# Moving sixteen row gathers behind the last message scatter and leaving three instead of seven fix tiles for the end of a graph layer kernel

## The chip, the cores and the metric

The kernel runs on one core of one Trainium2 chip. The metric is the device time of one execution in microseconds (us), as the median over several executions. Five engines work side by side: TensorE (PE, matmul; PEld is its weight load), VectorE (DVE), ScalarE (ACT), GpSimd (POOL) and SyncE (SP). In this kernel SP starts the plain transfers and POOL the indirect ones, whose row addresses come from a list (a gather reads such rows, a scatter writes them).

## The reference

A relational graph convolution with a residual and a layer norm, over 50,000 nodes of 256 features, 12,500 edges and 8 edge types; `dst` is sorted, and is drawn as 50,000 times the square of a uniform number.

```python
hx = jnp.einsum('ni,rio->rno', x, weight)
msg = hx[edge_type, src]
agg = jax.ops.segment_sum(msg, dst, num_segments=num_nodes)
node_repr = agg * jnp.asarray(ALPHA, x.dtype) ** 0.5
node_repr = node_repr + h_bias
loop_message = x @ loop_weight
node_repr = node_repr + loop_message * jnp.asarray(1.0 - ALPHA, x.dtype) ** 0.5
...
x = _layernorm(x + _L0_gnn_ref(edge_index, x, edge_type_8, L0_gnn_weight, L0_gnn_h_bias, L0_gnn_loop_weight), axis=-1)
```

## The kernel before

The nodes are cut into 98 blocks of 512 rows (the last is shorter), each of them two **mains** of 256 rows: 196 mains. A main is transposed on PE (L1144), split into a high and a low part on ACT (L1004) and DVE (L788), multiplied by the loop weight (L1167 adds the bias, L1176 twelve products), and its row statistics are taken on DVE (L795, L809). ACT scales it by the reciprocal deviation (`norm`, L1042), and SP stores the block into `out_rows` (`store_block`, L434). A row with no incoming edge is then done. For a row with edges the block holds the unscaled sum of x, loop product and bias, times a constant.

The edges, sorted by type, form 105 tiles of 128 **messages** in 53 pairs: POOL gathers their x rows (L562), PE multiplies them by the weight of their type, ACT moves the product (`move_message`, L1057), and POOL scatters it into the table `message_rows` in the order of `dst` (L569).

The 99 **fix tiles** end the work: tile i covers 127 consecutive edges. SP loads its message rows (`load_window`, L478), DVE builds a matrix of equal destinations (`same_keys`, L837), PE sums the messages of each destination (`fix`, L1201), ACT carries the last sum into the next tile (`carry`, L1065). POOL has meanwhile gathered the destinations' rows out of `out_rows` (`gather_fix`, L586); DVE adds the sum to them (`add_rows`, L844) and takes statistics (L849, L854, L861, L866), ACT normalizes (`fix_norm`, L1076), and POOL scatters the rows back (`scatter_fix`, L591). Gathers, statistics and scatters go by groups of four tiles; 16 tiles fit into `y_fix`. `add_rows` of a tile waits until all gathers of its group have landed. A gather may only read blocks that are stored; `blocks_for(i)` says how many must be, and `wait_stored` makes POOL wait for them. If a tile before `EARLY` had a destination at or above its `early_bound`, a repair loop behind everything else would do the rows again.

Nothing is scheduled by the hardware: every engine runs a hand-written list. `schedule` makes a list of **slots**, one per main or message pair, and each engine's loop over the slots says what it does in slot s for slots s-8 to s+4. Messages take the slots to 156, six pure mains follow, and from slot 165 to 248 (the fix stage) each slot holds a main and one or two fix tiles; `TAIL` tiles are left for slots behind the last main. On PE the first fix of a slot stands ahead of the slot's products and a second one behind them. A fix product waits until the rows of the tile two before it have been added (`f_summed`). ACT and DVE treat a block's normalization two to three slots behind it, SP stores it `STORE_LATE` = 6 slots behind it in its list.

Of the kernel before, what the change touches and what calls it, by code (L numbers as in the profile page):

```python
# [32 lines left out]
TAIL = 7  # L33
# [31 lines left out]
def gnn_layernorm_kernel(nc, x, src, dst, rel, weight, bias, loop_weight, out):  # L65
# [67 lines left out]
    EARLY_STEP = BROWS * (blocks_for(EARLY - 1) - blocks_for(AHEAD - 1)) // (EARLY - AHEAD)  # L133
    EARLY_ROW = min(BROWS * blocks_for(i) - EARLY_STEP * i for i in range(EARLY))

# [4 lines left out]
    with ExitStack() as ctx:  # L140
# [396 lines left out]
        def _(pool):  # L537
# [17 lines left out]
            pool.wait_ge(bound_made, 2)  # L555
            nc.gpsimd.affine_select(out=early_bound[:, :], in_=early_bound[:, :], compare_op=ALU.is_gt, fill=float(SKIP), base=EARLY,
# [47 lines left out]
            early_fix = 0  # L604
            for j in range(MPAIRS):
                if j + ROWS_RING < MPAIRS:
                    pool.wait_ge(turned, g_at[j] + 1)
                    gather(j + ROWS_RING)
                if j >= MPAIRS - 4:
                    if early_fix == 0:  # L610
                        pool.wait_ge(fix_lists_ready, 2)
                        pool.wait_ge(flags_ready, 2)
                        for i in range(2):
                            pool.wait_ge(late_stored[i], 16 * ((HELD - 1 - i) // 2 + 1))
                    for i in range(early_fix, early_fix + 2):
                        gather_fix(i)
                    early_fix += 2
                pool.wait_ge(message_moved, j + 1)
                scatter(j)
            assert early_fix == AHEAD  # L620
# [30 lines left out]
        def _(dve):  # L651
# [217 lines left out]
            def prepare_lists(k):  # L869
# [9 lines left out]
                if k == 1:  # L879
                    dve.wait_ge(keys_ready, 1)  # L880
                    dve.wait_ge(bound_made, 3)
# [415 lines left out]
```

## Time and profile before

| | us |
|---|---|
| median of 3 executions (753.68 to 757.34) | 756.22 |
| the profiled execution, its own time | 756.98 |
| its span, first to last instruction | 755.3 |
| fix stage, first to last bias product of a main | 450.5 to 703.3 |
| last POOL instruction of the tail ends | 744.1 |

The profiled execution is 0.76 us above the median, and 1.7 us of it lie outside the span. The share of busy time is a mean over stages with different limits; what a stage is worth is read from the waits in that stage. The granted clock of TensorE has two levels, 1.2 GHz (0.50) and 2.4 GHz (1.00); a mean between them is a stretch with both.

### The profile page before, as it was taken

What the parts mean: (1) busy time and instruction counts of PE and PEld (TensorE: products, weight loads), DVE (VectorE), ACT (ScalarE), POOL (GpSimd) and SP (SyncE); (2) the same over time, 40 slices, a digit from 0 to 9 for tenths busy, and PEclk for the clock granted to TensorE, in tenths of its full rate; (3) what the DMA queues carried; (4) which work ended last, traced back from release to release, by engine and by line L of the source; (5) the groups of instructions that cost most, each with busy time, mean ns of one, the idle gap of its engine ahead of it and who ended that gap; (6) DMA issues with size and microseconds to landing.
All of it is one profiled execution on the core that took longest, in us unless ns stands there. A gap on an engine that the chain in (4) does not pass through costs nothing. (4 is left out here: it accounts for less than half of the span.)

```text
span 755.3 us, 15565 instructions
## 1 busy us (share of the span) xinstructions
PE 633.6 (84%) x4470; PEld 566.6 (75%) x4470; DVE 553.4 (73%) x1843; ACT 484.2 (64%) x1150; POOL 466.0 (62%) x468
## 2 busy tenths in 40 slices
PE   1499999599999998999999999999899888988430
PEld 1378877588888898888989999878787786877310
DVE  4998654776676676767675679989989898889540
ACT  1857875256566666666766567778677777777620
POOL 6980000777777777777775740676776767676273
PEclk9999999799999999999999999999999999999855
DMA  4534455479888888988787589899999999996421
GB/s 146 175 103 131 158 167 169 122 266 335 290 283 300 304 297 307 310 297 289 275 283 223 178 294 291 256 314 319 331 326 297 328 316 331 314 329 211 155 92 41
DMA packets 71393, 187.92 MB, mean 249 GB/s; under 512 B 12890, under 2 KB 28672, under 8 KB 71311
## 3 DMA queue, kind: packets, MB, share of 16 engines
q1 hardware_dynamic: 51727, 139.68, 54.9%
q0 software_dynamic: 19584, 47.23, 19.0%
q8 instruction: 41, 0.67, 0.3%
q14 instruction: 41, 0.34, 0.2%
HBM read 107.60 MB, written 85.59 MB: 256 GB/s over the span
## 5 line engine op out<-in xcount | busy, mean ns | idle before, releaser
L788 DVE TENSOR_TENSOR xt_low<-xt_ps,xt_high 128x512 fp32r<-128x512 f32 x221 | 151.4, 685 | 91.3 <-ACT xt_high L1004 88.6
L1176 PE MATMUL y_ps<-w_high,xt_high 128*128 128x256 f32 x672 | 190.8, 284 | 0.0
L1176 PE MATMUL y_ps<-w_high,xt_low 128*128 128x256 f32 x672 | 190.5, 284 | 0.0
L1176 PE MATMUL y_ps<-w_low,xt_high 128*128 128x256 f32 x672 | 190.4, 283 | 0.0
L562 POOL DMA_INDIRECT gathered<-in_x,src_at x105 | 112.9, 1075 | 110.6 <-DVE edge_at L772 78.9
L1004 ACT ACTIVATE xt_high<-xt_ps 128x512 fp32r<-128x512 f32 x221 | 130.2, 589 | 40.0 <-PE xt_ps L1144 39.3
L591 POOL DMA_INDIRECT out_rows<-y_fix,fix_at x99 | 99.0, 1000 | 73.9 <-ACT y_fix L1076 51.0
L1042 ACT ACTIVATE y_out<-y_ps,rstd 128x256 f32<-128x256 f32 x336 | 138.9, 467 | 3.4 <-DVE rstd L826 3.2
L1144 PE MATMUL xt_ps<-ident,x_in 128*128 128x128 f32 (+1 forms) x784 | 118.8, 275 | 25.5 <-DMA x_in<-in_x 15.8
L1176 PEld LDWEIGHTS y_ps<-w_high,xt_low 128*128 128x128 f32 x672 | 128.6, 191 | 7.5
L569 POOL DMA_INDIRECT message_rows<-message_out,edge_at x105 | 106.2, 1012 | 43.3 <-issue 28.1
L1176 PEld LDWEIGHTS y_ps<-w_low,xt_high 128*128 128x128 f32 x672 | 129.2, 192 | 1.0
L1176 PEld LDWEIGHTS y_ps<-w_high,xt_high 128*128 128x128 f32 x672 | 129.0, 192 | 0.0
L586 POOL DMA_INDIRECT y_fix<-out_rows,fix_at x99 | 100.6, 1016 | 43.2 <-issue 42.5
L795 DVE BATCH_NORM_STATS2 stats<-y_ps 128x6 f32<-128x256 f32 x336 | 126.4, 418 | 0.0
L1144 PEld LDWEIGHTS xt_ps<-ident,x_in 128*128 128x128 f32 (+1 forms) x784 | 92.9, 142 | 28.5 <-issue 25.8
L1201 PE MATMUL y_ps<-message_in,same 128*128 128x256 f32 x198 | 66.7, 420 | 40.7 <-DVE y_fix L844 21.3
L1167 PE MATMUL y_ps<-bias_rows,ones_r 128*128 128x512 f32 x196 | 99.3, 506 | 0.9 <-ACT y_out L1042 0.7
L1028 ACT ACTIVATE std<-masked,eps 128x4 f32<-128x4 f32 x84 | 24.8, 295 | 93.8 <-DVE masked L812 92.0
L1176 PE MATMUL y_ps<-w_rel_low,xt_high 128*128 x212 | 65.1, 307 | 20.4 <-issue 14.2
L1201 PEld LDWEIGHTS y_ps<-message_in,same 128*128 128x128 f32 x198 | 30.9, 196 | 55.2 <-issue 54.6
L1076 ACT ACTIVATE y_fix<-y_fix,fix_shift,fix_rstd 128x256 f32<-128x256 f32 x99 | 53.5, 591 | 18.9 <-DVE fix_shift L866 18.9
(166 smaller groups left out, 1069.7 us busy)
## 6 DMA issues: line engine op xcount, KB each, us to landing
x_in<-in_x SPq DMA_DIRECT2D x97, 512.0 KB, 5.1
out_rows<-y_out SPq DMA_DIRECT2D x97, 512.0 KB
message_in<-message_rows SPq DMA_DIRECT2D x99, 128.0 KB
column_of<-out_rows SPq DMA_DIRECT2D x14, 512.0 KB
out_rows<-column_of SPq DMA_DIRECT2D x14, 512.0 KB, 3.9
keys<-key_table SPq DMA_DIRECT2D x12, 512.0 KB, 6.4
w_rel<-in_L_gnn_weight SPq DMA_DIRECT2D x1, 2048.0 KB, 13.5
gathered<-in_x,src_at POOLq DMA_INDIRECT x105, 4.5
```

The lines of the kernel that those rows point to most:

```text
L562: nc.gpsimd.indirect_dma_start(gathered[:, c % (2 * ROWS_RING), :], None, x, bass.IndirectOffsetOnAxis(ap=src_at[:, c:c + 1], axis=0), bou ...
L569: nc.gpsimd.indirect_dma_start(message_rows, bass.IndirectOffsetOnAxis(ap=edge_at[:, c:c + 1], axis=0), message_out[:, c % (2 * OUT_RING), ...
L586: nc.gpsimd.indirect_dma_start(y_fix[:, i % FIX_RING, :], None, out[0:rows, :], bass.IndirectOffsetOnAxis(ap=fix_at[:, i:i + 1], axis=0), ...
L591: nc.gpsimd.indirect_dma_start(out, bass.IndirectOffsetOnAxis(ap=fix_at[:, i:i + 1], axis=0), y_fix[:, i % FIX_RING, :], None, bounds_chec ...
L788: nc.vector.tensor_tensor(xt_low[:, q % XT_RING, :], xt_ps[q % 2][:, :], xt_high[:, q % XT_RING, :].bitcast(F32), ALU.subtract).then_inc(l ...
L795: last = nc.vector.bn_stats(stats[:, ln_slot(b), 2 * (m % 2) + t, :], product_tile(m_at[m], t))
L1004: nc.scalar.activation(to, xt_ps[q % 2][:, :], ACT.Copy).then_inc(copied, 1)
L1042: last = nc.scalar.activation(y_tile(m, t), product_tile(m_at[m], t), ACT.Copy, scale=rstd[:, ln_slot(b), i:i + 1])
L1144: last = nc.tensor.transpose(xt_ps[q % 2][:, at_column:at_column + parts], rows[t][:, k * P:(k + 1) * P], ident[0:parts, 0:parts])
L1167: nc.tensor.matmul(y_ps[bank[q]][:, :], ones_r[:, :], bias_rows[:, :], start=True, stop=False)
L1176: return nc.tensor.matmul(to, xt[:, at_row:at_row + P], w, start=start, stop=stop)
L1201: nc.tensor.matmul(f_tile(i), same[:, i % WINDOW_RING, :], message_in[:, i % WINDOW_RING, :], start=True, stop=True).then_inc(f_product, 1)
```

## The change

In POOL's list the first eight `gather_fix` no longer stand two by two ahead of the last four pairs' scatters; sixteen stand together behind the last scatter. `TAIL` falls from 7 to 3, so 96 instead of 92 fix tiles lie beside mains. A group at or past `LATE_LEAD` = 92 (tiles 92 to 95, and 96 to 98) is gathered after the scatter of two groups before it, not ahead of it; tiles 92 to 95 need 96 stored blocks (before: all 98). `early_bound` gets one more step.

```diff
-TAIL = 7
+TAIL = 3
...
-    AHEAD = 8
+    AHEAD = 16
+    LATE_LEAD = (FT - TAIL) // 4 * 4 - 4
...
-        s = g_at[MPAIRS - 4 + i // 2] - 5 if i < AHEAD else g_at[MPAIRS - 1] - 3 if i < AHEAD + 4 else f_at[4 * (i // 4) - 9] - 3
+        s = g_at[MPAIRS - 1] - 3 if i < AHEAD else f_at[4 * (i // 4) - 9] - 3 if i < LATE_LEAD else f_at[4 * (i // 4) - 2]
         return max(b + 1 for e, b in block_end.items() if e <= s)
 
     EARLY = (FT - TAIL) // 4 * 4
...
+            nc.gpsimd.affine_select(out=early_bound[:, :], in_=early_bound[:, :], compare_op=ALU.is_gt, fill=float(BROWS * blocks_for(LATE_LEAD)), base=LATE_LEAD,
+                                    pattern=[[0, 1]], channel_multiplier=-1).then_inc(bound_made, 1)
...
-                if j >= MPAIRS - 4:
-                    if early_fix == 0:
-                        pool.wait_ge(fix_lists_ready, 2)
-                        pool.wait_ge(flags_ready, 2)
-                        for i in range(2):
-                            pool.wait_ge(late_stored[i], 16 * ((HELD - 1 - i) // 2 + 1))
-                    for i in range(early_fix, early_fix + 2):
-                        gather_fix(i)
-                    early_fix += 2
                 pool.wait_ge(message_moved, j + 1)
                 scatter(j)
...
+            for i in range(AHEAD):
+                gather_fix(i)
             for n in range(FGROUPS):
-                for i in group_tiles(n + 2):
-                    if i == 4 * (n + 2) and n >= 2:
+                late = 4 * (n + 2) >= LATE_LEAD
+                if late:
+                    for i in group_tiles(n):
+                        pool.wait_ge(f_normed, i + 1)
+                        scatter_fix(i)
+                for i in group_tiles(n + 2) if n >= 2 else ():
+                    if i == 4 * (n + 2):
                         pool.wait_ge(fix_scattered[(n - 2) % 4], fix_gathers(n - 2))
                     gather_fix(i)
-                for i in group_tiles(n):
+                for i in () if late else group_tiles(n):
                     pool.wait_ge(f_normed, i + 1)
                     scatter_fix(i)
```

Two places show how the lists move. The first is POOL's list at the end of the messages, before: scatters of messages (L569), gathers (L586) and scatters (L591) of fix tiles.

```order
L569 DMA message_rows<-message_out,edge_at 12701x256 x6
L586 DMA y_fix<-out_rows,fix_at 128x256 x2
L569 DMA message_rows<-message_out,edge_at 12701x256 x2
L586 DMA y_fix<-out_rows,fix_at 128x256 x2
...
L569 DMA message_rows<-message_out,edge_at 12701x256
L586 DMA y_fix<-out_rows,fix_at 128x256 x4
L591 DMA out_rows<-y_fix,fix_at 50000x256 x4
L586 DMA y_fix<-out_rows,fix_at 128x256 x4
L591 DMA out_rows<-y_fix,fix_at 50000x256 x4
```

The same place of the change (L573, L590 and L595 are the three lines there):

```order
L573 DMA message_rows<-message_out,edge_at 12701x256 x13
L590 DMA y_fix<-out_rows,fix_at 128x256 x16
L595 DMA out_rows<-y_fix,fix_at 50000x256 x8
L590 DMA y_fix<-out_rows,fix_at 128x256 x4
L595 DMA out_rows<-y_fix,fix_at 50000x256 x4
```

Eight gathers left the gaps between the message scatters, and tiles 8 to 15 moved ahead of the first two groups' scatters; from the second group's scatter on the order is the old one.

The second place is POOL's list at the end of the program, with the semaphores that it waits for, before: the rows are the scatter of tiles 80 to 83, the gather of 92 to 95, the scatter of 84 to 87, the gather of 96 to 98, and eleven scatters.

```order
L591 DMA out_rows<-y_fix,fix_at 50000x256 [waits f_normed] x4
L586 DMA y_fix<-out_rows,fix_at 128x256 [waits stored2,stored1,stored3,stored0,fix_scattered3]
L586 DMA y_fix<-out_rows,fix_at 128x256 x3
L591 DMA out_rows<-y_fix,fix_at 50000x256 [waits f_normed] x4
L586 DMA y_fix<-out_rows,fix_at 128x256 [waits fix_scattered0]
L586 DMA y_fix<-out_rows,fix_at 128x256 x2
L591 DMA out_rows<-y_fix,fix_at 50000x256 [waits f_normed] x11
```

And of the change: the scatter of tiles 80 to 87, the gather of 92 to 95 (for 96 blocks), the scatter of 88 to 91, the gather of 96 to 98 (for all 98 blocks), and seven scatters.

```order
L595 DMA out_rows<-y_fix,fix_at 50000x256 [waits f_normed] x8
L590 DMA y_fix<-out_rows,fix_at 128x256 [waits stored2,stored1,stored3,stored0,fix_scattered3]
L590 DMA y_fix<-out_rows,fix_at 128x256 x3
L595 DMA out_rows<-y_fix,fix_at 50000x256 [waits f_normed] x4
L590 DMA y_fix<-out_rows,fix_at 128x256 [waits stored1,stored0,fix_scattered0]
L590 DMA y_fix<-out_rows,fix_at 128x256 x2
L595 DMA out_rows<-y_fix,fix_at 50000x256 [waits f_normed] x7
```

The wait for the very last block now stands ahead of three gathers and seven scatters instead of seven gathers and fifteen scatters, and an earlier wait, for block 95, has come in.

On DVE the list of slots 246 to 248 has the same operations as before; what changed is the tile in them. In the change, slot 246's `add_rows` (L848; before it was tile 88, now it is tile 92) waits for the gather semaphore of tiles 92 to 95, and behind it stand the statistics of mains 193 to 195 (L799) with their moments (L813, L816) and reciprocals (L830):

```order
L848 SCALAR_TENSOR_TENSOR y_fix<-y_fix,raw_scale,y_ps 128x256 [waits carried,f_product,fix_gathered3]
L841 TENSOR_SCALAR same<-keys,row_key 128x128 [waits f_product]
L799 BN_STATS stats<-y_ps 128x6 [waits product,moments]
L799 BN_STATS stats<-y_ps 128x6
L813 BN_AGGR mean_var<-stats 128x2 [waits stats_done]
L813 BN_AGGR mean_var<-stats 128x2 x3
L816 TENSOR_TENSOR masked<-mean_var,no_edge 128x4 [waits moments]
L853 BN_STATS fix_stats<-y_fix 128x6 [waits f_summed]
L848 SCALAR_TENSOR_TENSOR y_fix<-y_fix,raw_scale,y_ps 128x256 [waits carried,f_product,fix_gathered3]
L841 TENSOR_SCALAR same<-keys,row_key 128x128 [waits f_product,keys_loaded0]
L830 RECIPROCAL rstd<-std 128x4 [waits normed,std_ready]
```

Before, `fix_gathered2` (tiles 88 to 91) stood in the first row, and `fix_gathered3` first came behind the last main.

## Rows read from the trace of the kernel before

**Rows 1.** The page's own parts 1 and 2: busy time, busy tenths.

```profile
PE 633.6 (84%) x4470; PEld 566.6 (75%) x4470; DVE 553.4 (73%) x1843; ACT 484.2 (64%) x1150; POOL 466.0 (62%) x468
DVE  4998654776676676767675679989989898889540
POOL 6980000777777777777775740676776767676273
```

**Rows 2.** Windows: stretch, length, busy of each engine, granted clock, DMA share.

```profile
432.00:450.00 18.00, 17.98 (x146) 17.39 (x145) 13.74 (x50) 10.52 (x26) 9.22 (x10) 1.00 0.87 280
450.00:703.00 253.00, 231.17 (x1588) 202.25 (x1587) 227.79 (x893) 186.77 (x487) 165.24 (x164) 1.00 0.91 305
703.00:711.00 8.00, 3.34 (x19) 2.27 (x18) 6.84 (x35) 5.98 (x17) 0.09 (x1) 1.00 0.37 147
711.00:722.00 11.00, 1.19 (x2) 0.50 (x2) 0.00 (x0) 3.22 (x8) 5.06 (x5) 0.51 0.30 86
722.00:745.00 23.00, 5.96 (x10) 2.51 (x10) 7.74 (x29) 5.52 (x13) 16.92 (x18) 0.50 0.26 90
745.00:756.00 11.00, 0.00 (x0) 0.00 (x0) 0.00 (x0) 0.00 (x0) 0.00 (x0) 0.50 0.00 0
```

**Rows 3.** Groups of DVE by line, 450 to 703 us: busy, mean | idle before.

```profile
L788 DVE TENSOR_TENSOR xt_low<-xt_ps,xt_high 128x512 fp32r<-128x512 f32 x83 | 56.3, 678 | 13.5 <-ACT xt_high L1004 13.1
L844 DVE SCALAR_TENSOR_TENSOR y_fix<-y_fix,raw_scale,y_ps 128x256 f32<-128x256 f32 x89 | 41.0, 465 | 8.8 <-DMA y_fix<-out_rows,fix_at 8.7
L849 DVE BATCH_NORM_STATS2 fix_stats<-y_fix 128x6 f32<-128x256 f32 x88 | 36.0, 415 | 0.0
L837 DVE TENSOR_SCALAR same<-keys,row_key 128x128 f32<-128x128 f32 x89 | 25.8, 298 | 0.0
```

**Rows 4.** Timeline of PE: slot 248's bias product, its second fix, a tail fix.

```profile
703.29 0.50 PE L1167 MATMUL y_ps<-bias_rows,ones_r 128*128 128x512 f32 x1
...
705.07 0.60 PE L1201 MATMUL y_ps<-message_in,same 128*128 128x256 f32 x2
...
723.02 1.19 PE L1201 MATMUL y_ps<-message_in,same 128*128 128x256 f32 x2 [7.73 <-DVE y_fix L844]
```

**Rows 5.** Timeline of POOL: start, duration [idle before, what ended it].

```profile
437.69 1.02 POOL L569 DMA_INDIRECT message_rows<-message_out,edge_at  x1 [0.30 <-issue]
...
469.89 1.03 POOL L591 DMA_INDIRECT out_rows<-y_fix,fix_at  x1 [25.91 <-ACT y_fix L1076]
...
475.12 1.04 POOL L586 DMA_INDIRECT y_fix<-out_rows,fix_at  x1 [0.30 <-issue]
...
702.11 0.99 POOL L591 DMA_INDIRECT out_rows<-y_fix,fix_at  x1 [0.30 <-issue]
715.72 1.04 POOL L586 DMA_INDIRECT y_fix<-out_rows,fix_at  x1 [12.63 <-issue]
...
726.22 1.04 POOL L586 DMA_INDIRECT y_fix<-out_rows,fix_at  x1 [0.30 <-issue]
...
743.12 0.98 POOL L591 DMA_INDIRECT out_rows<-y_fix,fix_at  x1 [0.30 <-issue]
```

**Rows 6.** Timeline of DVE: `add_rows` in the stage, in slot 246, behind the mains.

```profile
485.07 0.48 DVE L844 SCALAR_TENSOR_TENSOR y_fix<-y_fix,raw_scale,y_ps 128x256 f32<-128x256 f32 x1 [0.15 <-DMA y_fix<-out_rows,fix_at]
...
701.85 0.45 DVE L844 SCALAR_TENSOR_TENSOR y_fix<-y_fix,raw_scale,y_ps 128x256 f32<-128x256 f32 x1
...
722.39 0.48 DVE L844 SCALAR_TENSOR_TENSOR y_fix<-y_fix,raw_scale,y_ps 128x256 f32<-128x256 f32 x1 [11.96 <-DMA y_fix<-out_rows,fix_at]
```

**Rows 7.** Timeline of ACT in the tail: block 95's norm, last mains' norms, last fix norms.

```profile
702.43 0.81 ACT L1042 ACTIVATE y_out<-y_ps,rstd 128x256 f32<-128x256 f32 x2
...
710.09 1.57 ACT L1042 ACTIVATE y_out<-y_ps,rstd 128x256 f32<-128x256 f32 x4
...
735.80 1.58 ACT L1076 ACTIVATE y_fix<-y_fix,fix_shift,fix_rstd 128x256 f32<-128x256 f32 x3 [0.44 <-DVE fix_shift L866]
```

**Rows 8.** Block stores issued by SP, 690 to 756 us: first and last start.

```profile
L434 SPq DMA_DIRECT2D out_rows<-y_out x5: 343/344/347, 691.9 to 711.7; - x5
```

More of the change, by code:

```diff
@@ L122, in gnn_layernorm_kernel @@
     MROWS = FTP * RUN + 1
-    AHEAD = 8
+    AHEAD = 16
+    LATE_LEAD = (FT - TAIL) // 4 * 4 - 4
     late_at = {g_at[4 + 3 * b]: b for b in range(HELD)}
     def blocks_for(i):
-        s = g_at[MPAIRS - 4 + i // 2] - 5 if i < AHEAD else g_at[MPAIRS - 1] - 3 if i < AHEAD + 4 else f_at[4 * (i // 4) - 9] - 3
+        s = g_at[MPAIRS - 1] - 3 if i < AHEAD else f_at[4 * (i // 4) - 9] - 3 if i < LATE_LEAD else f_at[4 * (i // 4) - 2]
         return max(b + 1 for e, b in block_end.items() if e <= s)
     EARLY = (FT - TAIL) // 4 * 4
-    EARLY_STEP = BROWS * (blocks_for(EARLY - 1) - blocks_for(AHEAD - 1)) // (EARLY - AHEAD)
-    EARLY_ROW = min(BROWS * blocks_for(i) - EARLY_STEP * i for i in range(EARLY))
+    EARLY_STEP = BROWS * (blocks_for(LATE_LEAD - 1) - blocks_for(AHEAD - 1)) // (LATE_LEAD - AHEAD)
+    EARLY_ROW = min(BROWS * blocks_for(i) - EARLY_STEP * i for i in range(LATE_LEAD))
     message_rows = nc.dram_tensor("message_rows", (MROWS, D), F32).ap()
@@ L555, in _ @@
             pool.wait_ge(bound_made, 2)
+            nc.gpsimd.affine_select(out=early_bound[:, :], in_=early_bound[:, :], compare_op=ALU.is_gt, fill=float(BROWS * blocks_for(LATE_LEAD)), base=LATE_LEAD,
+                                    pattern=[[0, 1]], channel_multiplier=-1).then_inc(bound_made, 1)
+            pool.wait_ge(bound_made, 3)
             nc.gpsimd.affine_select(out=early_bound[:, :], in_=early_bound[:, :], compare_op=ALU.is_gt, fill=float(SKIP), base=EARLY,
@@ L608, in _ @@
                     gather(j + ROWS_RING)
-                if j >= MPAIRS - 4:
-                    if early_fix == 0:
-                        pool.wait_ge(fix_lists_ready, 2)
-                        pool.wait_ge(flags_ready, 2)
-                        for i in range(2):
-                            pool.wait_ge(late_stored[i], 16 * ((HELD - 1 - i) // 2 + 1))
-                    for i in range(early_fix, early_fix + 2):
-                        gather_fix(i)
-                    early_fix += 2
                 pool.wait_ge(message_moved, j + 1)
                 scatter(j)
-            assert early_fix == AHEAD
-            for n in range(FGROUPS):
-                for i in group_tiles(n + 2):
-                    if i == 4 * (n + 2) and n >= 2:
+            pool.wait_ge(fix_lists_ready, 2)
+            pool.wait_ge(flags_ready, 2)
+            for i in range(2):
+                pool.wait_ge(late_stored[i], 16 * ((HELD - 1 - i) // 2 + 1))
+            for i in range(AHEAD):
+                gather_fix(i)
+            for n in range(FGROUPS):
+                late = 4 * (n + 2) >= LATE_LEAD
[5 more added lines that the diff above has]
+                    if i == 4 * (n + 2):
                         pool.wait_ge(fix_scattered[(n - 2) % 4], fix_gathers(n - 2))
                     gather_fix(i)
-                for i in group_tiles(n):
+                for i in () if late else group_tiles(n):
                     pool.wait_ge(f_normed, i + 1)
@@ L880, in prepare_lists @@
                     dve.wait_ge(keys_ready, 1)
-                    dve.wait_ge(bound_made, 3)
+                    dve.wait_ge(bound_made, 4)
                     link(nc.vector.tensor_tensor(key_eq[0:FTP, :], key_f[0:FTP, :], next_f[0:FTP, :], ALU.is_gt))
```

1 line of the change is left out of this document (removed).

## The prediction, made before the run

> **What bounds the kernel now.** I read the page's busy times first, then windows by stage, then the timelines of the stages that the change touches. Over the span PE is busiest, at 84% [rows 1], but the stages differ. In the pure mains around slot 160 PE is busy 17.98 of 18.00 us and DVE 13.74: PE bounds, at the full clock, 1.00 [rows 2]. In the fix stage, 450 to 703 us, DVE is busy 227.8 of 253 us, a share of 0.90; its largest idle pieces are 13.1 us for ACT's high parts and 8.7 us for gathers that land late [rows 2, 3]. In the tail, 703 to 745, no engine is full. There the chain decides: the last norms end at 710.09 + 1.57 = 711.66 us [rows 7], the last store is issued at 711.7 [rows 8], POOL, idle for 12.6 us, begins the gather of tile 92 at 715.72 and then issues 22 indirect transfers nearly without a pause, until 743.12 + 0.98 = 744.10 [rows 5]. From the first of the last three gathers, 726.22, to the last scatter, 743.12, are 13 steps, so a step is 1.30 us [rows 5]. From 745 to the end nothing computes [rows 2]; I keep those 11.2 us.
>
> **The front.** Eight gathers leave the gaps of the last message scatters. The last scatter comes at 437.69 us behind them; PE, which bounds there, does not wait in that stretch, 17.98 of 18.00 us [rows 2, 5], so an earlier scatter returns nothing. The sixteen gathers behind it take 16 x 1.30 = 20.8 us, to about 458. POOL stood idle for 25.9 us there, up to 469.89 [rows 5], and that idle time covers them; without it the 4 extra gathers would cost 5.2 us. I take 0. The wait of 0.15 us for tile 12 at 485.07 [rows 6] goes. The new operation that makes the bounds comes once, at the start, long before anybody reads them: 0.
>
> **The fix stage.** The count of slots stays, 84, but 96 tiles lie in them, not 92. A tile costs DVE 465 + 415 + 298 ns in its three larger operations [rows 3], 1.18 us; four cost 4.7 us. At the stage's busy share of 0.90 that is 5.2 us. The lower end is 0, if the four fit into DVE's 25.2 us of idle time. The upper end goes by the group: 253 us over 23 groups are 11.0 us, and one more group at the same rate would add 11.0. That can be so, because POOL, too, is close: a group needs eight transfers, 10.4 us of its 11.0. I take 5.2, since DVE is nearest to full.
>
> **The wait that comes in.** Now the tail. Slot 246's `add_rows` was tile 88, whose rows were there; it ran at 701.85 [rows 6]. Now it is tile 92, which needs block 95 stored and gathered. In times of before: the norm of block 95 ends at 702.43 + 0.81 = 703.24 [rows 7] and its store goes out then. The last store shows how long that takes: 711.7 to POOL's next gather at 715.72, 4.0 us [rows 5, 8]. From that first gather to the add of tile 92 were 722.39 - 715.72 = 6.7 us [rows 5, 6], for the same four tiles. So the add can run at 703.24 + 4.0 + 6.7 = 713.9, and DVE waits 12.1 us in slot 246. POOL is no later cause: its scatter of tiles 84 to 87 waits only for norms of two slots earlier.
>
> Behind the waiting add stand, on DVE, the statistics of mains 193 to 195. ACT needs those for the norms of blocks 96 and 97, SP needs the norms for the stores, and POOL needs the stores for the last three gathers. PE waits too: the first fix of slot 248 (tile 94) wants tile 92's rows added, and slot 248's products stand behind it. Before, the add of slot 246 was followed by the last norm's end 711.66 - 701.85 = 9.8 us later [rows 6, 7]. The same operations follow now, but PE will have stood still for some 9 us. Before, the clock granted was half, 0.51, from 711 to 722, after PE had been busy for only 3.3 of the 8 us ahead of it, and a pair of fix products took 1.19 us instead of 0.60 [rows 2, 4]. Slot 248's products took 705.07 - 703.29 = 1.8 us at full clock; at half they take 1.8 more, and two fix products 0.5 to 0.6 more each: 2.9 us in all. The last norm ends at 713.9 + 9.8 + 2.9 = 726.6 us, 14.9 later than before.
>
> The Trainium skill, "TensorE: Matmul & The Clock Gate", Part 1: The HAM clock gate, says that the throttled clock is the default and that activity releases it, so part of slot 248's products might run at 2.4 GHz again. By that the 2.9 us would shrink, and the sum with it, by at most 2.9. Rows of the tail never show the release: the clock is 0.50 through 722 to 745, though there PE has only single products [rows 2].
>
> **What the tail gives back.** From the last norm on: store, 4.0 us, first of three gathers at 730.6. POOL issues them in 3.9 us, the four scatters of tiles 92 to 95 in 5.2, and is free at 739.7. The rows of 96 to 98 are ready later: before, the first of these gathers was at 726.22 and the last of three norms ended at 735.80 + 1.58 = 737.38, so the first of the three, a third of 1.58 after 735.80, came 10.1 us behind the first gather [rows 5, 7]. That is 740.7, and three scatters end at 740.7 + 3.9 = 744.6. Before it was 744.1. So 12 transfers fewer behind the last store (22 before, 10 now), and a last store 14.9 us later, cancel to +0.5 us.
>
> **The sum** is 0 + 5.2 + 0.5 = 5.7 us on the profiled execution's 756.98, 762.7. That execution was 0.76 above the median of the three runs shown, 756.22, so I forecast 762.7 - 0.76, 762 us.
>
> A bound for the new wait from the other side: in the loaded stage a group's first gather at 475.12 was followed by its add at 485.07, 9.95 us and not 6.7 [rows 5, 6], at a DMA share of 0.91 [rows 2]. At 703 to 711 the share was 0.37, nearer to the quiet case, so I keep 6.7.
>
> **Rivals.**
> 1. *The stage absorbs the four tiles.* The 25.2 us of DVE's idle time speak for it. Against it: much of that idle time is waiting for ACT in a lockstep of slots. It gives 756.2 + 0.5 = 756.7, no change that can be told.
> 2. *The transfers of tile 92 land as slowly as in the loaded stage.* The wait grows by 3.3 us: 765.3. For it: the store of block 95 goes out while POOL scatters; against it the share of 0.37. The Trainium skill, "DMA: Bandwidth & Descriptors", Latency and other measured facts, says that HBM's access time is 0.2 us on average and 2 us at high load and rules the fixed cost of a transfer; by that rule this rival is the likelier the busier the memory still is. The trace agrees that load matters: 9.95 us against 6.7.
> 3. *A full group's time.* If POOL's ring of scatter, gather and landing sets the stage, the 24th group costs 11.0, not 5.2: 767.8.
> 4. *The other side: faster.* If DVE's wait in slot 246 were gone, the last store would stay at 711.7; first gather 715.72, first norm 10.1 later, POOL's end at 725.8 + 3.9 = 729.7, 14.4 us earlier than before. With the stage's 5.2 that is 747.0. Each us of the wait takes 1 us of this away, and the halved clock 2.9; the point from which the change is faster than now lies at a wait of about 14.4 - 2.9 - 5.2 = 6.3 us. For it: POOL's issue really is what ends the tail now. Against it: four gathers alone need 4 x 1.30 us behind the store's 4.0, so 6.3 us could be reached only if block 95's norm ended 6 us before that add; before, it ended 1.4 us behind it.
> 5. *It doesn't do what it says*: a tile's destination beyond its bound would start the repair loop. Tile 95 ends at edge 12,192, whose destination is by the reference about 50,000 x (12,192/12,500)^2 = 47,570, under 96 x 512 = 49,152. I give it no chance of its own.
>
> **How the numbers follow.** The forecast, 762, has a chance of 0.52 with a range of its own from 759 (clock released) to 765; rival 1 has 0.22, rival 2 0.10, rival 3 0.08, rival 4 0.08. About 0.5%, 3.8 us, can be told from no change here: faster is under 752.4, slower over 760.0. Faster: rival 4, 0.08. Same: rival 1 and the low edge of the forecast, 0.22 + 0.04 = 0.26. Slower: the rest of it with rivals 2 and 3, 0.66. The range takes in the forecast, rival 2 and rival 1 but for its lowest edge, and stops about at rival 3: 755 to 768.
>
> **What would show each step right or wrong.** Right: in slot 246 DVE waits about 12 us for the gather of `y_fix` while the last mains are still open, PE's last products come some 12 us behind the others at a granted clock near 0.50, POOL's end moves by no more than the stage does, and the stage's last bias product but one comes 5 us later than before. Wrong: an unchanged stage length (rival 1); a wait under 6 us (rival 4), or of 15 (rival 2); gathers late in most groups (rival 3). If PE bias products before 450 us came earlier than before, the front was worth something and I have missed it.

## The result and the profile after

The changed kernel takes 762.53 us (median of 4 executions, 761.59 to 765.24); the kernel before, beside it, 755.75 (4 executions). The ratio is 1.0097, with a 95% interval from 1.0059 to 1.0135: slower by about 1%, 0.5 us from the forecast of 762 and inside its range. The profiled execution took 761.66 us, its span is 759.9.

The page's busy times move little (they answer to [rows 1]):

```profile
PE 633.6 (83%) x4470; PEld 567.9 (75%) x4470; DVE 553.2 (73%) x1843; ACT 482.4 (63%) x1150; POOL 466.0 (61%) x469
```

The windows by stage (columns as in [rows 2]) already show the new place: a stretch from 710 to 722 in which no engine is busy for more than 4.07 of 12.00 us.

```profile
432.00:450.00 18.00, 17.97 (x141) 17.14 (x140) 14.36 (x51) 11.21 (x29) 13.03 (x13) 1.00 0.81 255
450.00:703.00 253.00, 227.00 (x1543) 198.13 (x1543) 224.28 (x879) 183.30 (x480) 166.55 (x166) 0.99 0.91 302
703.00:710.00 7.00, 4.13 (x28) 3.41 (x27) 3.61 (x18) 3.80 (x11) 2.79 (x3) 1.00 0.55 210
710.00:722.00 12.00, 3.03 (x11) 2.78 (x12) 3.59 (x18) 0.56 (x2) 4.07 (x4) 0.52 0.15 45
722.00:745.00 23.00, 5.06 (x14) 2.59 (x13) 7.71 (x34) 10.15 (x25) 11.49 (x12) 0.57 0.28 93
```

PE is as busy ahead of the stage as before (17.97 of 18.00 us). For the stage I take the time from the bias product of slot 165 to that of slot 247. In the timeline of PE, before:

```profile
450.54 0.50 PE L1167 MATMUL y_ps<-bias_rows,ones_r 128*128 128x512 f32 x1
...
700.87 0.50 PE L1167 MATMUL y_ps<-bias_rows,ones_r 128*128 128x512 f32 x1
```

and after (names shift by four lines: bias product L1171, fix L1205, `add_rows` L848, gather L590, scatter L595):

```profile
447.20 0.50 PE L1171 MATMUL y_ps<-bias_rows,ones_r 128*128 128x512 f32 x1
...
705.65 0.50 PE L1171 MATMUL y_ps<-bias_rows,ones_r 128*128 128x512 f32 x1
...
718.97 1.19 PE L1205 MATMUL y_ps<-message_in,same 128*128 128x256 f32 x2 [11.39 <-DVE y_fix L848]
719.60 0.99 PE L1171 MATMUL y_ps<-bias_rows,ones_r 128*128 128x512 f32 x1
...
724.72 0.67 PE L1205 MATMUL y_ps<-message_in,same 128*128 128x256 f32 x2 [0.72 <-ACT message_in L1069]
```

The stage grows from 250.33 to 258.45 us, by 8.1. Then PE stands still for 11.4 us ahead of slot 248, whose bias product and fix run at half clock, 0.99 and 1.19 us instead of 0.50 and 0.60 [rows 4]. The same wait in the timelines of DVE and POOL:

```profile
718.34 0.48 DVE L848 SCALAR_TENSOR_TENSOR y_fix<-y_fix,raw_scale,y_ps 128x256 f32<-128x256 f32 x1 [11.63 <-DMA y_fix<-out_rows,fix_at]
...
739.21 0.48 DVE L848 SCALAR_TENSOR_TENSOR y_fix<-y_fix,raw_scale,y_ps 128x256 f32<-128x256 f32 x1 [10.56 <-DMA y_fix<-out_rows,fix_at]
```

```profile
711.58 1.05 POOL L590 DMA_INDIRECT y_fix<-out_rows,fix_at  x1 [5.18 <-DMA out_rows<-y_out]
...
726.51 1.02 POOL L595 DMA_INDIRECT out_rows<-y_fix,fix_at  x1 [9.95 <-ACT y_fix L1080]
...
733.92 1.05 POOL L590 DMA_INDIRECT y_fix<-out_rows,fix_at  x1 [2.50 <-DMA out_rows<-y_out]
...
747.15 0.98 POOL L595 DMA_INDIRECT out_rows<-y_fix,fix_at  x1 [0.30 <-issue]
```

And ACT: block 95's norm, the last mains' norms, the last fix norms (they answer to [rows 7]).

```profile
707.22 0.81 ACT L1046 ACTIVATE y_out<-y_ps,rstd 128x256 f32<-128x256 f32 x2
...
728.30 1.57 ACT L1046 ACTIVATE y_out<-y_ps,rstd 128x256 f32<-128x256 f32 x4
...
743.18 1.58 ACT L1080 ACTIVATE y_fix<-y_fix,fix_shift,fix_rstd 128x256 f32<-128x256 f32 x3 [0.44 <-DVE fix_shift L870]
```

The reader can follow the wait row by row. Block 95's norm ends at 708.03. POOL, idle for 5.2 us, starts tile 92's gather 3.55 us later, when the store has landed. 6.76 us behind that DVE adds it, after 11.6 us of waiting. 11.5 us behind the add the last norm ends (729.87). From there to POOL's end are 18.3 us, instead of 32.4 before (711.66 to 744.10, [rows 5, 7]).

So the account of the profiled execution, 4.7 us over the one before (761.66 - 756.98): the stage +8.1, from slot 247's bias to POOL's end 42.48 instead of 43.23, or -0.75, what lies behind POOL's end and outside the span +0.7, and slot 165 starts 3.3 us earlier. The last can't be put down to the front: in the ten other kernels below that have exactly this front slot 165 starts at 447.3 to 451.8, and in the three with the old front at 449.2 to 450.5.

### The profile page after: what moved, and what is told of

Same layout as the page of the kernel before. It is cut to its first block and busy times, and to the rows that moved or that the text cites. A ratio compares the mean times of both kernels' runs of the same rounds, so it can differ in the third digit from the quotient of the medians.

```text
span 759.9 us, 15567 instructions
## 1 busy us (share of the span) xinstructions
PE 633.6 (83%) x4470; PEld 567.9 (75%) x4470; DVE 553.2 (73%) x1843; ACT 482.4 (63%) x1150; POOL 466.0 (61%) x469
## 5 line engine op out<-in xcount | busy, mean ns | idle before, releaser
L595 POOL DMA_INDIRECT out_rows<-y_fix,fix_at x99 | 98.9, 999 | 77.0 <-ACT y_fix L1080 55.3
L573 POOL DMA_INDIRECT message_rows<-message_out,edge_at x105 | 106.1, 1010 | 51.2 <-issue 35.1
L799 DVE BATCH_NORM_STATS2 stats<-y_ps 128x6 f32<-128x256 f32 x336 | 126.1, 417 | 0.0
L590 POOL DMA_INDIRECT y_fix<-out_rows,fix_at x99 | 100.6, 1016 | 37.4 <-issue 28.2
L1205 PE MATMUL y_ps<-message_in,same 128*128 128x256 f32 x198 | 66.0, 416 | 50.1 <-DVE y_fix L848 32.0
L1171 PE MATMUL y_ps<-bias_rows,ones_r 128*128 128x512 f32 x196 | 99.5, 508 | 1.7 <-ACT y_out L1046 1.3
L1180 PE MATMUL y_ps<-w_rel_low,xt_high 128*128 x212 | 64.9, 306 | 19.4 <-issue 14.2
L1205 PEld LDWEIGHTS y_ps<-message_in,same 128*128 128x128 f32 x198 | 30.8, 196 | 62.9 <-issue 62.1
L848 DVE SCALAR_TENSOR_TENSOR y_fix<-y_fix,raw_scale,y_ps 128x256 f32<-128x256 f32 x99 | 45.2, 464 | 33.8 <-DMA y_fix<-out_rows,fix_at 31.6
## 6 DMA issues: line engine op xcount, KB each, us to landing
w_rel<-in_L_gnn_weight SPq DMA_DIRECT2D x1, 2048.0 KB, 14.2
```

What stands on the lines that cost most here:

```text
L573: nc.gpsimd.indirect_dma_start(message_rows, bass.IndirectOffsetOnAxis(ap=edge_at[:, c:c + 1], axis=0), message_out[:, c % (2 * OUT_RING), ...
L590: nc.gpsimd.indirect_dma_start(y_fix[:, i % FIX_RING, :], None, out[0:rows, :], bass.IndirectOffsetOnAxis(ap=fix_at[:, i:i + 1], axis=0), ...
L595: nc.gpsimd.indirect_dma_start(out, bass.IndirectOffsetOnAxis(ap=fix_at[:, i:i + 1], axis=0), y_fix[:, i % FIX_RING, :], None, bounds_chec ...
L799: last = nc.vector.bn_stats(stats[:, ln_slot(b), 2 * (m % 2) + t, :], product_tile(m_at[m], t))
L1171: nc.tensor.matmul(y_ps[bank[q]][:, :], ones_r[:, :], bias_rows[:, :], start=True, stop=False)
L1180: return nc.tensor.matmul(to, xt[:, at_row:at_row + P], w, start=start, stop=stop)
```

## The experiments

Each ran beside the kernel before, which took 757.6 to 757.7 us there, where it took 755.75 beside the changed kernel; a difference between two kernels that did not run side by side is uncertain by about these 2 us. Lengths of stages, single waits and rows are those of the one profiled execution of each kernel.

**The front alone.** The kernel before with the sixteen gathers behind the last scatter, and TAIL still 7.

```diff
-    AHEAD = 8
+    AHEAD = 16
...
-                    for i in range(early_fix, early_fix + 2):
-                        gather_fix(i)
...
+            for i in range(AHEAD):
+                gather_fix(i)
```

> The kernel before with only the front of the change: sixteen gathers behind the last message scatter, seven tiles still at the end, POOL's tail list as before. Theory (the front is covered by POOL's 25.9 us of idle time and returns nothing): ratio 1.000, within 0.004. Rival (the new place of the gathers is what made the fix stage longer): the stage from the first to the last bias product grows by 5 to 8 us, ratio 1.007 to 1.010.

758.95 us (12 executions), ratio 1.0016 with its 95% interval [0.9986, 1.0046]; the stage 251.1, slot 165 at 451.4. The front gives and costs nothing that can be told.

**The wait alone.** The changed kernel with TAIL = 7, so that only the front, the order in the tail and the later bound stay.

```diff
-TAIL = 3
+TAIL = 7
```

> The change with TAIL back at 7: 92 tiles beside mains as before, but now tiles 88 to 91 are the group that is gathered behind the scatter and waits for block 95. Theory (the wait in slot 246 has a price of its own): the stage is as long as before, DVE waits 11 to 12 us in slot 246 for tile 88, the last norm ends 13 to 14 us later than before and, with seven tiles still to come behind it, POOL ends near 754 us, 10 later than before; ratio 1.010 to 1.014. Rival (the wait is hidden, the four tiles beside mains are the whole loss): ratio 1.000, within 0.004.

770.50 us, ratio 1.0174 [1.0131, 1.0217]; the stage is back at 250.5. The timeline of DVE shows the wait, now for tile 88, and POOL's last scatter ends at 756.15:

```profile
712.97 0.48 DVE L848 SCALAR_TENSOR_TENSOR y_fix<-y_fix,raw_scale,y_ps 128x256 f32<-128x256 f32 x1 [11.59 <-DMA y_fix<-out_rows,fix_at]
```

The theory is right in its sign and too low in its size: 12.8 us over the kernel before. The last norm ends at 724.14, 12.5 later than before, and POOL's end follows it by 32.0 us, as it did before by 32.4. I had counted on POOL's list, now 18 transfers behind the last store instead of 22; it gives nothing, because POOL waits for ACT's norms:

```profile
747.38 1.02 POOL L595 DMA_INDIRECT out_rows<-y_fix,fix_at  x1 [4.72 <-ACT y_fix L1080]
```

**The wait taken away.** Two kernels with TAIL = 3, in which POOL gathers tiles 92 to 95 ahead of the scatters of 84 to 87, and behind the store of block 92 or of block 93 instead of 95. The second (the first has -8 for the -7):

```diff
-... else f_at[4 * (i // 4) - 2]
+... else f_at[4 * (i // 4) - 7]
...
-                late = 4 * (n + 2) >= LATE_LEAD
+                late = 4 * (n + 2) >= EARLY
```

> The change, but tiles 92 to 95 need 93 stored blocks instead of 96, and are gathered ahead of the scatter of tiles 84 to 87 again; only tiles 96 to 98 stay behind the scatter. Theory (the wait in slot 246 eats the gain of the shorter list): the stage keeps its extra 8 us, DVE waits under 1 us in slot 246, the last norm ends about 8 us later than before, POOL ends 3.9 + 4.0 + 10.1 us or so behind it, at 738, 6 us earlier than before; ratio 0.990 to 0.994. Rival (the last store and the chain of the last three tiles are the tail in any order): ratio 1.00 to 1.01.

> The changed kernel with the gathers of tiles 92 to 95 ahead of the scatters of tiles 84 to 87, and behind the store of block 93 instead of 95 (the variant that ran in 750.18 took block 92). Block 93 ends in slot 240, four slots or some 12 us ahead of block 95, and the wait in slot 246 was 11.6. So the wait should be 0 to 2 us: ratio 0.988 to 0.993, by 0 to 2 us above the variant with block 92. If the wait is instead set by POOL (its four gathers and the landing, which that variant hid), it stays above 5 us, and the ratio comes to 1.0 or more.

750.18 us, ratio 0.9894 [0.9851, 0.9938], and 750.23 us, 0.9915 [0.9887, 0.9943]: both faster than either kernel. With block 92 the add of tile 92 does not wait at all; with block 93 it waits 1.0 us:

```profile
707.96 0.48 DVE L848 SCALAR_TENSOR_TENSOR y_fix<-y_fix,raw_scale,y_ps 128x256 f32<-128x256 f32 x1 [1.00 <-DMA y_fix<-out_rows,fix_at]
...
726.57 0.48 DVE L848 SCALAR_TENSOR_TENSOR y_fix<-y_fix,raw_scale,y_ps 128x256 f32<-128x256 f32 x1 [10.27 <-DMA y_fix<-out_rows,fix_at]
```

Tile 92's gather begins there at 701.24, 6.7 us ahead of the add. The last norm ends at 717.35, POOL at 735.50. By the medians the changed kernel is 12.3 us slower than this one, by the two ratios to the kernel before 1.8%, or 14 us; it differs from it only in when those four gathers go out. In the reference's draw of `dst` the bound by block 93 lies at row 48,128, 658 above the largest destination of tile 95; by block 92 it is 146.

**POOL's list in the tail.** The kernel before with tiles 84 to 91 scattered ahead of the gathers that wait for the last block.

```diff
+                late = 4 * (n + 2) >= EARLY
+                if late:
+                    for i in group_tiles(n) if n != FGROUPS - 3 else ():
+                        pool.wait_ge(f_normed, i + 1)
+                        scatter_fix(i)
...
-                for i in group_tiles(n):
+                for i in () if late else group_tiles(n):
```

> The kernel before with only POOL's tail list changed: the scatters of tiles 84 to 91 stand ahead of the gathers that wait for the last block, nothing else. Theory (POOL's issue ends the tail): the eight scatters fall into POOL's 12.6 us of idle time before 715.7, 14 transfers follow the last store instead of 22, PE and ACT need 1.9 us a tile for the last seven, POOL ends near 738 us, 6 earlier than before; ratio 0.990 to 0.994. Rival (the chain of the last seven tiles over PE, ACT and DVE ends the tail, not POOL's list): ratio 0.998 to 1.002.

758.44 us, ratio 1.0018 [0.9993, 1.0043]. My theory fell. POOL is idle again, though it has 14 transfers left instead of 22 (timelines of PE and POOL, fix L1210, scatter L591):

```profile
726.53 1.19 PE L1210 MATMUL y_ps<-message_in,same 128*128 128x256 f32 x2 [10.61 <-DVE y_fix L853]
728.44 1.19 PE L1210 MATMUL y_ps<-message_in,same 128*128 128x256 f32 x2 [0.72 <-ACT message_in L1074]
```

```profile
736.33 1.02 POOL L591 DMA_INDIRECT out_rows<-y_fix,fix_at  x1 [8.23 <-ACT y_fix L1085]
```

The gathers slipped behind the eight scatters (the first one begins at 719.21, 3.5 us later than before), and then the seven tiles go through PE, ACT's carry and DVE one after the other, 1.91 us each at half clock (728.44 - 726.53). POOL ends at 745.10, against 744.10 before: what the shorter list gave, the later gathers and the chain took.

**Eleven tiles in the tail.** The kernel before, with 88 tiles in the stage.

```diff
-TAIL = 7
+TAIL = 11
```

> The kernel before with eleven tiles behind the last result block instead of seven: 88 tiles in the 84 slots of the stage instead of 92. It gives the slope of the stage on the other side of the kernel before, whose stage took 250.33 us (251.13 in its variant with the sixteen gathers), and 258.45 with 96 tiles. Four tiles less by the share of DVE (1.18 us a tile at 0.9, as I forecast): 245.1. By the 8.1 us that came for four tiles more: 242. By a whole group's time: 239.3. If the stage has other work to do in the time that is given back: 249 to 251. The tail grows: between the kernel with three tiles behind the block and no wait (18.2 us from its last norm to POOL's end) and the kernel before (32.4) are 14.2 us for four tiles; so the whole should come 14 less 5 to 8 later, a ratio of 1.007 to 1.012.

757.33 us, ratio 1.0006 [0.9983, 1.0028], below what I expected, 1.007 to 1.012. The stage is 241.56 us, 8.8 shorter. The tail from the last norm (701.41) to POOL's end (744.46) is 43.1 us, only 10.6 longer than before. So four tiles cost the stage 8.8 to 9.6 us from 88 to 92 (250.3 to 251.2 in the four kernels with 92 tiles). From 92 to 96 they cost 4.9 to 6.4 in the two kernels without the wait (256.05 and 256.70) and 7.3 to 8.1 in the changed kernel (258.45), while the tail returns 10.6 and 14.3 us.

**What sets the stage: POOL's transfers.** The changed kernel without half of the stage's scatters.

```diff
+    LEFT_OUT = range(9, 80, 2)
...
             def scatter_fix(i):
+                if i in LEFT_OUT:
+                    return
...
```

> The changed kernel, in which the second and fourth scatter of every group from tile 9 to tile 79 are left out (36 of 99; those rows keep what their blocks stored). It asks what sets the stage's 258.45 us between the bias products of slots 165 and 247. POOL loses 36 x 1.30 = 46.8 us of issue there, and the memory as many transfers; DVE, ACT and PE keep all their work. Theory: DVE nearly sets the stage; then only its idle pieces behind late gathers, 9.4 us, can go, and the stage lies between 249 and 258. Rival: POOL's ring of gathers and scatters sets it, 10.4 us of each group's 11.2; with 7.8 a group the ring falls away and the stage comes well below 249. The program's ratio to the kernel before: 0.997 to 1.009 by the theory, below 0.997 by the rival.

756.44 us, ratio 0.9978 [0.9958, 0.9999]; the stage 254.01. 46.8 us less for POOL shorten it by 2 to 4.4 us, against 256.05 to 258.45. So POOL's ring doesn't set it; that this lies in the range I gave for DVE doesn't speak for DVE, as the next run shows. Some 3.4 us of the lower time lie behind the last scatter, of which below.

**What sets the stage: DVE.** The changed kernel with shorter statistics: 32 of 256 columns for 72 tiles.

```diff
-... y_fix[:, i % FIX_RING, :]).then_inc(f_stats, 1)
+... y_fix[:, i % FIX_RING, 0:32 if 8 <= i < 80 else D]).then_inc(f_stats, 1)
```

> The changed kernel, in which the statistics of tiles 8 to 79 read 32 columns of a tile instead of 256 (72 operations of DVE; the norms of these tiles use the statistics of the 32). DVE's operation took 414 ns; one on 2 columns took 157, so that at most 257 ns, 18.5 us in all, go from DVE, and nothing from POOL, ACT, PE or the memory. Theory, DVE sets the stage: at a busy share of 0.9 the stage of 258.45 us shortens by 13 to 20 us, to 238 to 245, and the program to 0.98 to 0.995 of the kernel before. Rival, POOL's ring sets it: the stage keeps 255 to 259, the ratio 1.005 to 1.010, and POOL's waits take what DVE gives back.

760.83 us, ratio 1.0043 [1.0018, 1.0067]; the stage 256.81. From 460 to 690 us the groups of DVE by line show the cheaper operation (33.2 us in the kernel with block 93), and the waits of DVE where its time went:

```profile
L853 DVE BATCH_NORM_STATS2 fix_stats<-y_fix 128x6 f32<-128x32 f32 (+1 forms) x83 | 16.8, 213 | 0.0
```

```profile
DVE xt_low L792 <- ACT xt_high L1008: 16.7, 31, 1.1
DVE y_fix L848 <- DMA y_fix<-out_rows,fix_at: 15.7, 15, 2.2
```

In the kernel with block 93 these two waits are 13.2 and 8.7 us (12.9 and 9.4 in the changed kernel). Of the 16.4 us less work on the engine that I had taken for the bound, 10 to 10.5 come back in these two waits alone. The stage's length isn't DVE's busy time, and the step of my prediction that used it has fallen.

**What sets the stage: PE's waits in double slots.** From the 84 bias products and the fix products between them: in the kernel with block 93 a slot with one fix tile lasts 2.93 us on the mean and one with two (a double slot) 4.45, of which PE waits 1.22. One such slot, the timeline of PE there:

```profile
577.55 0.67 PE L1205 MATMUL y_ps<-message_in,same 128*128 128x256 f32 x2 [0.39 <-ACT message_in L1069]
579.46 0.67 PE L1205 MATMUL y_ps<-message_in,same 128*128 128x256 f32 x2 [0.81 <-DVE y_fix L848]
```

Four tiles more in the stage are four slots more of this kind, by these means 4 x 1.52 = 6.1 us, so this was the next theory. In this kernel DVE adds the first tile of a double slot earlier:

```diff
                 low(s + 2)
+                for f in fs[:-1]:
+                    add_rows(f)
                 if kind_before == "m" and s > HOLD:
...
-                for f in fs:
+                for f in fs[-1:]:
                     add_rows(f)
```

> The variant that gathers tiles 92 to 95 behind block 93 (750.2 us, stage of 256.7 from slot 165 to 247), and in the eleven slots that hold two tiles DVE adds the first of the two right behind its low part, ahead of the statistics of the main before and of the tile before. Nothing is left out; no other slot changes. New theory of the stage: PE sets it, and a tile more costs what a slot with two tiles takes longer than one with one (4.45 against 2.93 us), 1.2 us of which is PE's wait, nearly always for this add before the next slot's fix product (0.8 to 1.3 us) and in half of them 0.4 for ACT's carry. Then 0.7 to 1.2 us of each of the eleven go: the stage comes to 244 to 249, the ratio to the kernel before to 0.976 to 0.983. Rival, DVE or the memory sets the stage, and PE's wait is only where it shows: the wait moves to the statistics, the low parts or another slot, the stage keeps 254 to 258, the ratio 0.988 to 0.994.

749.56 us, ratio 0.9905 [0.9873, 0.9936]; the stage 256.1. The wait goes where it was meant to go: the same slot now reads

```profile
575.57 0.67 PE L1207 MATMUL y_ps<-message_in,same 128*128 128x256 f32 x2 [0.37 <-ACT message_in L1071]
576.96 0.67 PE L1207 MATMUL y_ps<-message_in,same 128*128 128x256 f32 x2 [0.28 <-ACT message_in L1071]
```

and a double slot lasts 3.89 us, 0.56 less. But the 71 others last 3.005, 0.08 more: -6.2 and +5.6. The theory fell as well. Two more kernels, one that brings ACT's carry forward in the double slots too, and one that adds early in every slot:

```diff
+                if len(fs) == 2:
+                    copy_xt(s + 2)
+                    carry(fs[0])
                 if s - 2 in block_end and s - 2 >= HOLD:
                     deviation(block_end[s - 2])
...
-                copy_xt(s + 2)
-                for f in fs:
+                if len(fs) < 2:
+                    copy_xt(s + 2)
+                for f in fs[-1:]:
                     carry(f)
```

> As the variant with the early adds in the slots with two tiles, and in the same slots ACT's high part and its carry of the first tile come ahead of the two deviations, which wait for DVE. If the 0.4 us that PE waits for this carry in half of those slots is on the path, the stage is 2 to 4 us shorter than with the early adds alone, the ratio 0.973 to 0.980; if not, the two agree within 1 us, or this one is later by as much as the deviations and the norms behind them are.

```diff
                 low(s + 2)
+                for f in fs[:1]:
+                    add_rows(f)
...
-                for f in fs:
+                for f in fs[1:]:
                     add_rows(f)
```

> As the variant with the early adds, but in every slot of the stage: the first tile's add stands ahead of the statistics also where a slot has one tile. In a slot with one tile PE waited 0.15 us on the mean, mostly not for the add, so by the theory (PE sets the stage, through the add in slots with two tiles) this gives no more than the early adds in eleven slots, within 3 us. Against it: a gather that lands late then holds back the statistics of the main as well, whose norms free the banks of PE, so it may be 2 to 8 us slower than with the eleven alone. If DVE's order as such bounded the stage it would be faster than the eleven by more than 3.

The carry: 750.18 us, ratio 0.9900 [0.9866, 0.9933], the stage 255.7; double slots 0.21 shorter, the others 0.03 longer. The early add in every slot: 784.22 us, 1.0356 [1.0321, 1.0391], the stage 289.5. My expectation gave 2 to 8 us for that loss and it was 33. The waits of PE there, 460 to 690 us:

```profile
PE y_ps L1207 <- ACT message_in L1071: 38.7, 38, 3.6
```

In the kernel with block 93 it is 6.9 us. No operation was added; one add stands a place earlier in DVE's list, and a slot with one tile takes 3.45 us on the mean instead of 2.93. But the loss isn't spread over the slots. The timelines show it where my expectation had its doubt, at gathers that land late. The moved add now waits for them ahead of the statistics (L848); ACT waits for the moments from those statistics (L1034), with its carry behind that; PE waits for the carry (L1207), and then runs its bias product (L1173) and most of that slot at half clock:

```profile
497.11 0.48 DVE L848 SCALAR_TENSOR_TENSOR y_fix<-y_fix,raw_scale,y_ps 128x256 f32<-128x256 f32 x1 [1.92 <-DMA y_fix<-out_rows,fix_at]
```

```profile
498.90 0.30 ACT L1034 ACTIVATE std<-masked,eps 128x4 f32<-128x4 f32 x1 [2.48 <-DVE masked L816]
```

```profile
501.27 1.02 PE L1207 MATMUL y_ps<-message_in,same 128*128 128x256 f32 x2 [3.31 <-ACT message_in L1071]
501.78 0.93 PE L1173 MATMUL y_ps<-bias_rows,ones_r 128*128 128x512 f32 x1
```

The window of that slot (columns as in [rows 2]):

```profile
501.80:505.70 3.90, 3.90 (x22) 3.77 (x20) 3.87 (x18) 2.32 (x6) 2.11 (x3) 0.61 0.43 123
```

This comes nine times in the stage, with 2.8 to 3.7 us of idle PE each. The nine slots that end with the stop and the nine behind them take 90.8 us, where 18 slots of 2.93 would take 52.7; the other 53 slots with one tile take 2.91 us each, as without the moved add. So the 33 us are not the price of the order in every slot, but of late gathers that the order lets through to the statistics, ACT and PE. And up to 12 of them are the clock. The stage in one window, with block 93 and with the adds moved, shows PE busy for 230.43 and for 242.30 us with the same products, and idle for 26.3 and 47.2:

```profile
449.20:705.90 256.70, 230.43 (x1578) 201.54 (x1577) 229.62 (x901) 187.39 (x490) 171.24 (x171) 1.00 0.90 303
...
449.10:738.58 289.48, 242.30 (x1578) 213.20 (x1577) 232.69 (x899) 185.81 (x490) 172.09 (x172) 0.95 0.82 270
```

**Both reliefs together.** The early adds of the double slots and half of the scatters left out, to see whether POOL had caught what PE gave back.

> The early adds in the eleven slots with two tiles (stage of 256.1 us: those slots 0.56 us shorter each, the 71 others 0.08 longer each, so that nothing came of it) together with the second and fourth scatter of each group from tile 9 to 79 left out (alone 254.01, against 256.0 to 258.45; those rows keep what their blocks stored). What is open is why the stage kept its length when PE's wait in the eleven slots fell by 0.8 us each and when DVE lost 17 us of work. Theory A, two limits lie close together: POOL's list (eight transfers of 1.30 us are 10.4 of a group's 11.0) catches what PE gives back, as late gathers. With 7.8 a group POOL can't, and PE's 11 x 0.56 stay: the stage comes to 246 to 250, 4 to 8 below the scatters left out alone, ratio 0.973 to 0.982. Theory B, the slots' lockstep of PE, ACT and DVE (carry, high part, statistics) catches it, not POOL: then the stage is 252 to 255, as with the scatters left out alone, ratio 0.983 to 0.989.

745.03 us, ratio 0.9829 [0.9798, 0.9860]; the stage 254.71, as with the scatters left out alone. That is the length that theory B, the slots' lockstep, gave; theory A's 246 to 250 did not come. PE's wait for ACT's carry is 13.3 us, as with the early adds alone (13.1):

```profile
PE y_ps L1213 <- ACT message_in L1077: 13.3, 31, 0.9
PE y_ps L1213 <- DVE same L847: 3.1, 5, 0.9
```

Its ratio lies between the ranges of A and B, for a reason that neither theory had: POOL's last scatter ends at 734.82 us of a span of 743.2, so 8.4 us lie behind it, where the early adds alone have 11.8 (733.06 of 744.9).

## Why the prediction was right, point by point

**The number: near, in part by luck.** The sum gave 762.7 us for the profiled execution, and it took 761.66. The stage came out 2.9 us longer than its term and the tail 1.25 shorter; the end behind POOL's last scatter, which I had kept, grew by 0.7, and slot 165 began 3.3 us earlier in this execution, for which the sum had no term. They nearly cancel.

**The front: right.** Forecast 0; the front alone is 1.0016 with an interval about 1. The sign that I had set against it, bias products that come earlier, did appear in the profiled execution (447.20 instead of 450.54), but not with the front alone (451.44).

**The stage: the right sign, the size near, the reason wrong.** The term was 5.2 us, four tiles' DVE time at DVE's busy share. The profiled execution shows 8.1, the two kernels with as many tiles and no wait in slot 246 show 4.9 to 6.4. What the profiled execution has beyond them is one late gather in the midst of the stage. DVE waits 2.38 us for it, PE stands still for 2.27 us, and a stretch at half clock follows, which neither the kernel before nor those two have in their stages:

```profile
550.90 0.48 DVE L848 SCALAR_TENSOR_TENSOR y_fix<-y_fix,raw_scale,y_ps 128x256 f32<-128x256 f32 x1 [2.38 <-DMA y_fix<-out_rows,fix_at]
```

```profile
553.50:556.90 3.40, 3.40 (x16) 2.87 (x14) 3.13 (x15) 0.69 (x3) 0.99 (x1) 0.50 0.95 225
```

But DVE's share isn't the mechanism: taking 16.4 us from DVE left the stage as it was, so that a size near 5.2 is luck. DVE was not even "nearest to full": the row that I took its 227.79 us from has PE busy for 231.17 of the 253 [rows 2]. Nor is the mechanism rival 3's ring of POOL, nor PE's wait in the double slots alone. What remains is argued more than shown: in the kernels that relieve one engine or one wait, waits elsewhere in the slot take the relief back (ACT's high part, ACT's carry, late gathers). Which hand-off is the tightest in a slot with one tile stays open; ACT's high part and carry, which stand behind a deviation that itself waits for DVE, weren't moved in those slots, and no run took work from PE, which is as full as DVE in the stage.

**The wait in slot 246: right, and shown.** Forecast 12.1 us from 4.0 + 6.7; measured 11.6 from 3.55 + 6.76. Rival 2, the loaded landing of 9.95 us, is out. Taking the wait away alone returns 12.3 us by the medians; having it alone costs 12.8.

The Trainium skill, "DMA: Bandwidth & Descriptors", Latency and other measured facts, on which rival 2 leaned, lets the fixed cost grow with the memory's load. The trace agrees as far as it goes: the DMA share was 0.15 from 710 to 722, and from the first gather to the add were 6.76 us, the quiet case.

**The clock: the right place, a smaller price.** From the add to the last norm were 11.5 us, where I had 9.8 + 2.9 = 12.7, so the clock and PE's restart cost 1.7 us and not 2.9. The windows behind the restart show the granted clock:

```profile
718.00:723.00 5.00, 4.03 (x16) 3.78 (x17) 4.38 (x19) 0.56 (x2) 0.00 (x0) 0.50 0.00 0
723.00:726.00 3.00, 1.68 (x5) 0.58 (x4) 1.39 (x5) 1.90 (x5) 0.00 (x0) 0.81 0.00 0
...
724.10:727.50 3.40, 0.67 (x2) 0.30 (x2) 2.79 (x13) 3.40 (x9) 0.99 (x1) 1.00 0.00 0
```

I had written that no row of the tail shows the clock released; these do. The 0.81 is a mean of both levels, and from 724.10 on the clock is 1.00, behind 5 us in which PE was busy for 4.03. By then most of slot 248's products were done, at 1.2 GHz; the fix at 724.72 took 0.67 us again. The rule of the Trainium skill that I had set beside it, "TensorE: Matmul & The Clock Gate", Part 1: The HAM clock gate, that activity releases the throttle, agrees with these windows.

**The tail: right within 1.3 us.** Forecast +0.5: the last norm 14.9 later and 14.4 less behind it. Measured -0.75: from slot 247's bias to the last norm 24.22 us instead of 10.79, so 13.4 later, and 14.2 less behind it. That I put the 14.4 down to POOL's list of transfers was half the reason: with seven tiles PE, ACT and DVE need nearly as long for their chain as POOL for its list, and the shorter list, with the gathers 3.5 us later for it, gave nothing.

**Rival 4 was the version to build.** I priced it at 747.0 us; with the gathers moved ahead it is 750.2, beside 757.7 for the kernel before. Its wait had to lie below 6.3 us, and it came to 0 and 1.0. The argument against it, that the store and four gathers can't come earlier, held only as long as the gather waited for block 95; in the reference's draw nothing in tiles 92 to 95 needs more than block 92.

## What to carry to other kernels

When work is moved from a tail under other work, look first at what its first step now waits for: here the move was worth some 7 us (750.2 against 757.7), and a wait for a store that none of the moved rows needed took 12. An engine that is busy 90% of a stage need not bound it: take work from it, and if its idle time grows by as much, something else sets the pace. Where engines wait for one another in every slot, a wait removed at one place is worth only what no other place returns, so the stage's length is to be measured, not the wait. And an operation that can wait for a transfer belongs behind those that other engines wait for: one add put ahead of the statistics passed each late gather on to three engines, and then to the clock.

## What the runs showed of the hardware that wasn't expected

A stop of PE can cost more than its length. With the adds moved, nine stops of 2.8 to 3.7 us in the stage each left the slot behind them with 3.6 to 4.0 us instead of 2.9, at a granted clock of 0.61 in the slot shown; PE's busy time grew by 11.9 us for the same products. In the changed kernel one stop of 2.27 us was followed by a stretch at 0.50 as well. TensorE's clock also came back during the tail: 0.50 from 718 to 723 us and 1.00 from 724.10 to 727.50, behind slot 248's burst, while the single fix products of the kernel before never brought it above 0.50 in its tail [rows 2].

What lies behind POOL's last scatter I had kept as fixed. It is 11.1 to 11.2 us in the kernels with the old front and 11.8 with the new one (759.9 - 748.13 after), but 8.4 in the two that leave out 36 scatters of the stage, although the last nineteen tiles are all scattered there. The difference is one instruction, the drain that closes POOL's list. Its rows in the kernel before, after, and with half of the scatters (the three numbers behind x1 are its duration in ns, the next its start in us):

```profile
L140 POOLq DRAIN  x1: 8403/8403/8403, 746.6 to 746.6; - x1
...
L141 POOLq DRAIN  x1: 9057/9057/9057, 750.6 to 750.6; - x1
...
L142 POOLq DRAIN  x1: 5627/5627/5627, 748.9 to 748.9; - x1
```

By the last two, 36 transfers fewer shorten the drain by 3.43 us, or 95 ns each. That isn't the whole rule, for the kernels before and after have the same number of transfers and 0.65 us between them; why is open.
